# Moving queries, images and outputs once per tile, and ScalarE's sum copies behind its squares

**Profiler page.** The page is one execution under the profiler, slowest core; times in us unless marked ns, Lnnn a source line. Parts: engine busy times, 40 slices in busy tenths (PEclk is TensorE's granted clock), DMA queues, the critical chain, the costliest instruction groups (busy, mean ns, idle before and its releaser), DMA issues. The chain is left out here.

```text
span 5868.9 us, 139134 instructions
## 1 busy us (share of the span) xinstructions
PE 5355.7 (91%) x43062; PEld 3788.7 (65%) x43062; DVE 3896.2 (66%) x14034; ACT 2415.0 (41%) x6894; POOL 2372.6 (40%) x3910
## 2 busy tenths in 40 slices
PE   5999999999779999999999999997999997699999
PEld 2444444444367878888888887886666665477777
DVE  4666666655577888877888887885666667344444
ACT  0111111111156666666666666663333333333333
POOL 1444444444355555555555555551222222122221
PEclk8999999999879999999999999998999999899999
DMA  4444444433334444434444444443122121222221
GB/s 180 156 132 163 132 135 159 133 120 121 101 103 115 118 115 117 118 110 114 116 112 118 117 117 115 118 118 113 62 93 91 64 93 47 84 79 89 80 93 74
DMA packets 601665, 650.72 MB, mean 111 GB/s; under 512 B 172208, under 2 KB 502328, under 8 KB 590040
## 3 DMA queue, kind: packets, MB, share of 16 engines
q1 hardware_dynamic: 443016, 497.76, 27.1%
q10 hardware_dynamic: 157904, 144.22, 7.3%
HBM read 363.90 MB, written 278.00 MB: 109 GB/s over the span
## 5 line engine op out<-in xcount | busy, mean ns | idle before, releaser
L1496 PE MATMUL proj_ps<-proj_w_sb,proj_h 128*128 128x512 f32 x3072 | 1349.3, 597 | 0.0
L1496 PEld LDWEIGHTS proj_ps<-proj_w_sb,proj_h 128*128 128x128 f32 x3072 | 578.5, 191 | 746.7 <-issue 727.1
L1399 DVE SCALAR_TENSOR_TENSOR proj_lin<-proj_ps,proj_rstd,proj_wbias_sb 128x512 f32<-128x512 f32 x384 | 283.8, 746 | 499.0 <-PE proj_ps L1496 493.3
L1795 POOL TENSOR_TENSOR scan_b_step<-scan_core,scan_rate_last 128x128 f32<-128x128 f32 x512 | 324.6, 634 | 643.8 <-DVE scan_core L2054 643.8
L2263 PE MATMUL scan_ps_y<-scan_o_t,proj_wo_sb 128*128 128x128 f32 x4096 | 571.3, 283 | 2.1 <-ACT scan_o_t L1898 2.1
L2263 PEld LDWEIGHTS scan_ps_y<-scan_o_t,proj_wo_sb 128*128 128x128 f32 x4096 | 501.3, 193 | 32.7 <-ACT scan_o_t L1898 2.6
L1864 ACT ACTIVATE scan_square<-scan_ps_z 128x64 f32<-128x64 f32 x1024 | 219.2, 219 | 521.8 <-PE scan_ps_z L2182 489.0
L1308 POOL TENSOR_TENSOR proj_by_cos<-proj_lin,proj_rope 128x512 f32<-128x512 f32 x256 | 333.4, 1315 | 167.4 <-DVE proj_lin L1399 125.6
L1314 POOL TENSOR_TENSOR proj_gk<-proj_rec,proj_gain_sb 128x256 f32<-128x256 f32 x256 | 181.2, 728 | 531.8 <-DVE proj_rec L1420 531.8
L2194 PE MATMUL scan_ps_w<-scan_step,scan_record 64*128 64x128 f32 x4088 | 358.3, 295 | 11.5 <-DVE scan_step L2059 11.4
L266 POOL TENSOR_TENSOR fourier_spec<-fourier_prod 128x448 f32<-128x448 f32 (+1 forms) x80 | 86.7, 1083 | 697.4 <-DVE fourier_prod L410 697.4
(11 more groups left out here) (315 smaller groups left out, 12375.6 us busy)
## 6 DMA issues: line engine op xcount, KB each, us to landing
scan_record<-records SPq DMA_DIRECT2D x258, 392.0 KB
records<-proj_rec ACTq DMA_DIRECT2D x256, 392.0 KB, 3.8
spectra<-fourier_spec SPq DMA_DIRECT2D x16, 2112.0 KB, 6.4
fourier_spec<-spectra SPq DMA_DIRECT2D x16, 2112.0 KB, 8.2
proj_h<-x SPq DMA_DIRECT2D x32, 1024.0 KB, 6.5
queries<-proj_q ACTq DMA_DIRECT2D x128, 256.0 KB, 3.8
gradients<-scan_stored SPq DMA_DIRECT2D x512, 64.0 KB
scan_q_in<-queries SPq DMA_DIRECT2D x32, 1024.0 KB, 5.8
```

The costliest lines, as they stand in the source:

```text
L1399: v.scalar_tensor_tensor(lin[q][:, n], ps[q][n][:], rstd[k][:, j:j + 1], T.wbias[:, n], ALU.mult, ALU.add).then_inc(lin_sb.sem, 1)
L1496: last = pe.matmul(ps[j % 2][n][:], h[k][:, ct, j * P:(j + 1) * P], T.w[:, n, ct], start=ct == 0, stop=ct == CT - 1)
L1795: v.tensor_tensor(b_step[g][:], core[g][:], rate_last[g][:, :, 2:3].broadcast_to([P, PB, HD]), ALU.mult).then_inc(b_step_sb[g].sem, 1)
```

**Timings so far.**

- time, median of 3: 5882.6 us
- profiled execution: 5870.75 us, span 5868.9 us, mean granted clock 0.966
- TensorE busy, whole span: 5355.7 us (91%)
- VectorE, ScalarE, GpSimd busy: 3896.2, 2415.0, 2372.6 us
- joined stage, 2100 to 2500 us: TensorE busy: 366.89 of 400 us, clock 0.97, DMA share 0.43
- image load of 1 MB, issue to landing: 8.5 / 11.8 / 12.9 us (least, median, most)
- query load of 1 MB, issue to landing: 5.4 / 5.8 / 7.3 us

**Reference program.**

```python
def step(carry, inp):
    W1c, b1c = carry
    xq, xk, xv, et = inp
    Z1 = xk @ W1c + b1c
    grad = _ln_l2_bwd(Z1, xv - xk, g, bb)
    Attn1 = jnp.tril(xq @ xk.swapaxes(-1, -2))
    b1_bar = b1c - jnp.tril(et) @ grad
    Z1_bar = xq @ W1c - et * Attn1 @ grad + b1_bar
    last_eta = et[..., -1, :, None]
    W1n = W1c - (last_eta * xk).swapaxes(-1, -2) @ grad
    b1n = b1c - (last_eta * grad).sum(-2, keepdims=True)
    return ((W1n, b1n), xq + _ln(Z1_bar, g, bb, EPS_IN))
...
return _ln(out, post_w, post_b, EPS_IN) @ o_w.T
...
x = x + _L0_conv_ref(_gn(x), ...)          # layer 0
x = x + _L1_conv_ref(_gn(x), ...)          # layers 1 to 3 follow
```

**Modification.** Loads of queries and images and stores of outputs are cut into four, one per image, and issued once per tile: queries in even steps at lag 3, images and outputs in odd steps at lags 6 and 8, each directly behind the load of a record. The semaphores are counted per image. On ScalarE the copies of the carried sums (`keep_sum`, in steps 1 and 2 of a superchunk) come after the group's squares instead of before the turned query, the norm and the keys.

```diff
-        q_loaded = [one(f"q_loaded{q}", 16) for q in range(2)]
+        q_loaded = [one(f"q_loaded{b}", 16) for b in range(B)]
...
+            def load_queries(tile):
+                if tile:
+                    t, b, sc, par, half = tile
+
+                    if not (isinstance(t, int) and t < 8):
+                        sp.wait_ge(qb_sb.sem, qb_sb.at(t - 3, 0))
+                    sp.dma_start(q_sb[par][:, b].rearrange("p h e -> p (h e)"), q_in[b, bass.ds((t - b) * (P // B), P)]).then_inc(q_loaded[b].sem, 16)
+
+            def load_image(tile):
+                if tile:
+                    t, b, sc, par, half = tile
+
+                    if not (isinstance(t, int) and t < 8):
+                        sp.wait_ge(y_ps.sem, y_ps.at(t - 1, 0))
+                    sp.dma_start(x_sb[par][:, b * CT:(b + 1) * CT], x_view[:, b * CT:(b + 1) * CT, bass.ds((t - b - 1) * (P // B) + P // B, P)]).then_inc(x_loaded[b].sem, 16)
+
+            def store_outputs(tile):
+                if tile:
+                    t, b, sc, par, half = tile
+                    sp.wait_ge(y_done.sem, y_done.at(t, 1))
+                    sp.dma_start(o_view[:, b * CT:(b + 1) * CT, bass.ds((t - b - 2) * (P // B) + P // B * 2, P)], y_sb[par][:, b * CT:(b + 1) * CT]).then_inc(y_gone[b].sem, 16)
...
                     load_record((c + 2) % RING, s + 2)
-                if c == 1 and (scan or p == 0) and (not isinstance(v, int) or v * 2 + p):
-
-                    sp.dma_start(x_sb[1 - p][:], x_view[:, :, bass.ds((v * 2 + p - 1) * P, P)]).then_inc(x_loaded[1 - p].sem, 16)
+                if at.odd:
+                    load_image(at.tile(IMAGE))
+                    store_outputs(at.tile(LEAVE))
+                else:
+                    load_queries(at.tile(QUERIES))
...
-                if c == 7 and (not isinstance(v, int) or v):
-
-                    sp.wait_ge(y_done.sem, y_done.at(v * 8 + p * 4 - 4, 0))
-                    sp.dma_start(o_view[:, :, bass.ds((v * 2 + p - 2) * P, P)], y_sb[p][:]).then_inc(y_gone[p].sem, 16)
...
-                elif scan and c == 3:
-
-                    if not isinstance(v, int):
-                        sp.wait_ge(qb_sb.sem, qb_sb.at(v * 8 + p * 4 - 4, 0))
-                    sp.dma_start(q_sb[p][:].rearrange("p b h e -> p b (h e)"), q_in[:, bass.ds((v * 2 + p) * P, P)].rearrange("b n c -> n b c")
-                                 ).then_inc(q_loaded[p].sem, 16)
...
                 if scan:
                     state_out(1, at)
-                if scan and at.c in (1, 2):
-                    keep_sum(at.c % GR, at)
                 if at.odd:
                     if kq:
                         query_turned(kq)
...
                 if scan:
                     spread(1, at.s)
+                if scan and at.c in (1, 2):
+                    keep_sum(at.c % GR, at)
```

More of the change, by code:

```diff
@@ L1518, in scan_and_read @@
     KQ, OUT, NORM, PROJ, LEAVE = 4, 5, 6, 7, 8
+    QUERIES, IMAGE = 3, 6
     x_view = x_in.rearrange("b (k c) h w -> c (b k) (h w)", c=P)
@@ L1643, in scan_and_read @@
         sum_kept = sig("sum_kept", HP)
-        q_loaded = [one(f"q_loaded{q}", 16) for q in range(2)]
+        q_loaded = [one(f"q_loaded{b}", 16) for b in range(B)]
         grad_in = [one(f"grad_loaded{q}", 32) for q in range(2)]
-        x_loaded = [one(f"x_loaded{q}", 16) for q in range(2)]
-        y_gone = [one(f"y_gone{q}", 16) for q in range(2)]
+        x_loaded = [one(f"x_loaded{b}", 16) for b in range(B)]
+        y_gone = [one(f"y_gone{b}", 16) for b in range(B)]
         turn_q = one("turn_q")
@@ L1773, in _ @@
                     sp.wait_ge(grad_gone[g][q].sem, grad_gone[g][q].at(SC * 4, 0))
-            for q in range(2):
-                sp.wait_ge(y_gone[q].sem, y_gone[q].at(SC // 2, 0))
+            for b in range(B):
+                sp.wait_ge(y_gone[b].sem, y_gone[b].at(SC, 0))
         @block.gpsimd
@@ L1816, in shifted @@
                 t, b, sc, par, half = tile
-                pool.wait_ge(q_loaded[par].sem, q_loaded[par].at(half, 16))
+                pool.wait_ge(q_loaded[b].sem, q_loaded[b].at(sc, 16))
                 pool.wait_ge(o_done.sem, o_done.at(t, 0))
@@ L1911, in leave @@
                 act.wait_ge(y_ps.sem, y_ps.at(t, 1))
-                act.wait_ge(y_gone[par].sem, y_gone[par].at(half, 0))
+                act.wait_ge(y_gone[b].sem, y_gone[b].at(sc, 0))
                 act.wait_ge(stats_sb.sem, stats_sb.at(t, 0))
@@ L2238, in tile_query_turn @@
                 t, b, sc, par, half = tile
-                pe.wait_ge(q_loaded[par].sem, q_loaded[par].at(half, 16))
+                pe.wait_ge(q_loaded[b].sem, q_loaded[b].at(sc, 16))
                 if proj:
@@ L2264, in tile_project @@
                 if n == 0:
-                    pe.wait_ge(x_loaded[par].sem, x_loaded[par].at(half, 16))
+                    pe.wait_ge(x_loaded[b].sem, x_loaded[b].at(sc, 16))
                 done = pe.matmul(ps_y[:, n], T.ident[:], x_sb[par][:, b * CT + n], start=False, stop=True)
```

**After the run.** Run time went down by 1.6%.

| | before | after |
|---|---|---|
| time, median | 5881.0 us (5872.5 to 5885.1) | 5779.9 us (5775.8 to 5797.9) |
| ratio, 95% interval | | 0.984 [0.982, 0.986] |
| profiled span | 5868.9 us | 5796.0 us |
| TensorE's waits for records, whole joined stage | 109.9 us in 64 | 64.6 us in 65 |

Both spans have the same first 1.59 ms: the first record is transposed at 1592.3 us before and 1591.8 us after, the last at 3967.4 and 3897.3 us. So 70 us of the 72.9 lie in the joined stage.

What follows compares the result with a forecast made beforehand. TensorE was taken to set the joined stage's pace. Some 70 us from fewer collisions and 25 us from the copies' move made 95 us, so 5788 us, 8 times in 10 between 5710 and 5875 us.

Steps and rivals of the forecast that it cites:

- some 70 us on the transfers: Joined stage: cutting the transfers removes collisions with record loads, some 70 us, as smaller waits stay.
- a bit over a third of 200 us: Joined stage: share expected of the upper bound, 32 times 6.3 us, about 200 us with all collisions gone.
- the total of 95 us: Whole kernel: 70 us from fewer collisions and 25 us from moving the copies of the sums, giving 5788 us.
- The image as the burst that matters: Record transposes after the image load: the 1 MB image issued behind the record goes with 3.49 us of TensorE idleness.
- the bytes beside the record: Record loads: same bytes in pieces of a quarter shrink the burst in flight beside one record; waits some 3.2 us per superchunk.
- one collision: Step after the image load: 15.0 us at mean clock 0.77 against 8.7 us quiet, costing about 6.3 us.
- The copies' move: Turned query: moving the sums' copies, 1.25 us, out of its way saves 0.9 us of waiting per superchunk, 25 us.
- The other side: Odd steps' records slowed by pieces: four waits of some 2.5 us per superchunk, about 6040 us; slower by over 0.2%: 0.14.

**Why the prediction was right.**

**Where the time came from.** TensorE sets the pace of the joined stage, and what it lost was waits at the transposes of the next step's record: 109.9 us over the stage before, 64.6 us after. That is the main cause of the gain of 101 us (5881.0 to 5779.9 us, ratio 0.984; on a second chip 88 us, ratio 0.986). With the transfers cut and nothing else changed the kernel took 5801.3 us beside 5847.1 us, and 5801.1 us beside 5863.7 us on another chip: 46 and 63 us. The forecast had put some 70 us on the transfers, so the term was too large. It was a guess, a bit over a third of 200 us, and no row said why a third; that the total of 95 us came out so close is in part luck. The other 25 us came from the copies of the sums: 5775.8 us with them moved, 5801.1 us without, on one chip.

**The image as the burst that matters.** The forecast read one long wait, 3.49 us in the superchunk's third step, as the image load's doing. The whole trace bears that out: 25 of the 64 waits for records end 8 to 10.5 us after the issue of an image load, and they hold 64.0 of the 109.9 us. The image cut alone gave 28.3 us of the 45.9 us that all cuts gave on that chip; queries and outputs, which the forecast gave no share of their own, gave 16.8 us, and with them cut the waits behind the whole image loads fell to 42.0 us. So this reading was right in direction and incomplete.

**Why a 1 MB transfer makes a record late.** The forecast took the bytes beside the record for the cause, and didn't ask why a load of 392 KB takes 8 to 11 us from issue to use. The trace has it: while a record is under way, with no 1 MB transfer beside it, the DMA share (the mean busy share of the core's 16 DMA engines) stands flat at 0.25 to 0.27, a quarter of 16 engines. The Trainium skill's page "DMA: Bandwidth & Descriptors", section "Why a DMA increments its semaphore by 16 and not by 1", says that a transfer goes to the largest number of engines, up to 16, that divides the slowest dimension of both sides. The record's source has the 4 pairs of heads outermost, which by that rule is, as an estimate, 4 engines, and the 0.25 agrees. With each record loaded in four transfers of 32 partitions, and queries, images and outputs still at 1 MB, all waits for records vanished and the kernel fell to 5713.2 us beside 5859.7 us. Each of the four landed in 2.7 us (median). So the large transfers did harm because the record's own load had no slack; the change made the bursts smaller and left that load as it was, and TensorE still waits 2.0 us per superchunk (64.6 us in 32). That the number of engines and not merely the splitting did it rests on the DMA share, which was 0.83 and then 0.60 in the 4 us after the issue, where the load in one transfer shows 0.61 and then 0.25; splitting a record without spreading it over more engines was not measured.

**The clock.** The forecast priced one collision with the clock: 6.3 us for a step with 3.49 us of idleness, as its mean granted clock fell to 0.77, a mix of 1.2 and 2.4 GHz. After the change the third step of a superchunk took 9.2 us at the full 2.4 GHz. But over the stage the change won little by the clock. From the first transposes of a record to the last:

| kernel | length, us | TensorE busy, us | idle, us | granted clock |
|---|---|---|---|---|
| before | 2375.1 | 2168.4 | 206.7 | 0.96 |
| after | 2305.5 | 2162.2 | 143.3 | 0.96 |
| before, record in four transfers | 2222.5 | 2100.3 | 122.2 | 0.99 |

The same matmuls kept TensorE busy some 6 us less after the change, and it was idle some 63 us less: nearly all of the 69.6 us is waiting. With the records in four transfers the stage is 152.6 us shorter than before (traces of two chips), some 85 us of it idleness and 68 us busy time at a higher clock. So the kernel gained more, 146.5 us, than the 110 us of waits for records that it lost. From 1700 to 3800 us its clock is 1.00, where the kernel before has 0.97 and the one after 0.98:

```profile
1700.00:3800.00 2100.00, 1999.72 (x28251) 1768.57 (x28250) 1805.66 (x9098) 1450.59 (x5062) 1264.73 (x2634) 1.00 0.46 124
```

The Trainium skill's page "TensorE: Matmul & The Clock Gate", section "Part 1: The HAM clock gate", says that the gate passes fewer pulses when the engine has been idle; these rows agree.

**The copies' move, the step that failed.** The forecast added 25 us for it as a saving of its own: 0.9 us of waiting for the turned query in each superchunk. Beside the cut transfers it gave 25.3 us, but alone, on another chip, it gave nothing: 5852.9 us beside 5847.1 us, ratio 1.0013 [0.9996, 1.003], though the wait was gone from the trace. So it didn't stand by itself as a term of the sum, and that it came to 25 us beside the cuts is luck as far as the working goes. The forecast also missed half of what the move does. As the waits for records fell, from 109.9 us before to 49.3 and 38.8 us with the transfers cut alone, TensorE's wait for the copied keys ahead of the output transposes grew, from 11.2 to 27.7 and 33.1 us; with the records in four transfers and the copies unmoved it is 37.4 us. The move takes this wait away as well: on one chip it went from 27.7 to 5.3 us, with 8.0 us more of short waits for the keys in another place. Why the move gave nothing alone stays open; that TensorE then waited for the late record instead is argued and not shown.

**The other side.** The fear was that pieces beside every odd step's record would make four waits of 2.5 us in each superchunk. After the change there are 65 waits of 1.0 us in 32 superchunks, two in each, 2.0 us against the feared 10 us: pieces of a quarter do cost something, but less than the bursts did (3.4 us per superchunk).

**What to carry to other kernels.**

When an engine waits for a load that was issued a whole step ahead, look at the DMA share while that load is under way before looking for what collides with it: here a flat 0.25 was the sign of a load that ran narrow, and loading it in four transfers (146.5 us) was worth more than cutting its neighbours (46 to 63 us). Cutting large transfers into pieces helped this load, which had no slack; where it was early, cuts and copies' move together gave 35.6 us. A wait that is removed is not yet time saved: here one for copied keys grew by some 17 to 22 us as those for records fell, and the move that took it away gave 25.3 us beside the cuts and nothing alone.

**What was not expected of the hardware.**

The pieces are slow for their size. An output store of 1 MB landed in 6.1 us (median) and a query load in 5.8 us before; their pieces of 256 KB, issued behind a record, took 7.8 and 7.6 us after. With the records in four transfers the same pieces took 4.2 and 2.8 us, and the uncut image load 7.0 us instead of 11.8 us. Transfers not issued behind a record show none of this: the uncut query load took 6.8 us there instead of 5.8 us, the uncut output store 5.9 us instead of 6.1 us. So for a transfer issued behind a record, the landing time here is told more by that narrow load than by its own size.

The kernel before differed by up to 0.6% between chips (5847 to 5881 us), as much as some of the effects, and only ratios from one comparison tell these apart. The kernels with cut transfers hardly differed: 5801.3 and 5801.1 us without the copies' move, 5779.9 and 5775.8 us with it. Why the one varies and the others don't is open.
